# Attention and gated-weight FFN on eight cores: the products of Wvu and Wo spread over units of the first query block, and the last query norm moved into the attention

### Which function is being tuned?

```python
# x: (8, 2048, 1024), D 1024, 8 heads of 256, latent 64, H 4096
q  = (x @ Wq.T).reshape(b, t, 8, 256)
kv = x @ Wkv_down.T                              # (b, t, 64)
k  = (kv @ Wk_up.T).reshape(b, t, 8, 256)
v  = (kv @ Wv_up.T).reshape(b, t, 8, 256)
attn = softmax(einsum('bqhd,bkhd->bhqk', q, k) / 16)
out  = einsum('bhqk,bkhd->bqhd', attn, v).reshape(b, t, 2048) @ Wo.T
x = layernorm(x + out)
# FFN: weights carry a token-dependent product, scaled
h = gelu(x @ W1.T + scale * einsum('bsd,bhd->bsh', x, m1) + b1)
x = layernorm(x + h @ W2.T + scale * einsum('bsh,boh->bso', h, m2) + b2)
```

### What does the change do?

The halves of BT are made one matmul a unit: half i in four units in a row from unit 8, 15, 23, 30, 38, 45, 53 and 60, and evacuated in the unit after the fourth. The last query norm (qn 15) leaves the start of the attention: its two halves go through PY in units 3 and 5, their maxima in units 4 and 6, and the bias that needs them (used in the fourth query block only) after that; the maximum of norm 14 comes ahead of the evacuation of query 15. At the kernel's start, four conversions of the second x block move ahead of an evacuation on ScalarE and VectorE, and four more ahead of another. SyncE's program is unchanged.

```diff
-BT_U = {10: 0, 12: 1, 22: 2, 24: 3, 36: 4, 38: 5, 50: 6, 52: 7}
+BT_MM = {8 + 15 * p + 7 * half + j: (2 * p + half, j) for p in range(4) for half in range(2) for j in range(4)}
+BT_EV = {8 + 15 * p + 7 * half + 4: 2 * p + half for p in range(4) for half in range(2)}
...
+        def qn_half(k):
+            e.wait_ge(a_sqq, 16)
+            e.wait_ge(v_kt, 8)
+            e.wait_ge(v_qm, 15 + k)
+            e.matmul(PY[:], masks[:, k, :], SQ[:, 3, :], start=True, stop=True).then_inc(pe_qn)
...
             if n == 1:
-                e.wait_ge(v_qm, 16)
+                e.wait_ge(v_qm, 15)
...
-        def bt_half(p, half):
-            i = 2 * p + half
-            e.wait_ge(s_wo, 64 * (p + 1))
-            if i == 0:
-                e.wait_ge(s_wvu, 16)
-            ge(e, v_btv, i)
-            for j in range(4):
-                mm = e.matmul(PY[:], WVU[:, 4 * p + j, :], WO[:, j, half * 512:(half + 1) * 512],
-                              start=(j == 0), stop=(j == 3))
-            mm.then_inc(pe_bt)
+        def bt_mm(i, j):
+            p, half = divmod(i, 2)
+            if j == 0:
+                e.wait_ge(s_wo, 64 * (p + 1))
+                if i == 0:
+                    e.wait_ge(s_wvu, 16)
+                    e.wait_ge(v_qm, 17)
+                ge(e, v_btv, i)
+            mm = e.matmul(PY[:], WVU[:, 4 * p + j, :], WO[:, j, half * 512:(half + 1) * 512],
+                          start=(j == 0), stop=(j == 3))
+            if j == 3:
+                mm.then_inc(pe_bt)
...
         scores(0)
-        qn(15)
         scores(1)
...
-            if qi == 0 and u in BT_U:
-                bt_half(BT_U[u] // 2, BT_U[u] % 2)
+            if n in (3, 5):
+                qn_half((n - 3) // 2)
+            if n in BT_MM:
+                bt_mm(*BT_MM[n])
...
+        for c in range(4):
+            xq(1, c)
         q_evac(1)
         av(6)
         av(7)
-        for c in range(4):
-            xq(1, c)
         qm(0)
-        q_evac(2)
         for c in range(4, 8):
             xq(1, c)
+        q_evac(2)
...
+                if n == 15:
+                    qm(14)
                 q_evac(n)
-                qm(n - 1)
+                if n < 15:
+                    qm(n - 1)
...
-        qm(15)
-        e.wait_ge(v_qm, 16)
-        bias(4, slice(24, 32))
+        def qm_half(k):
+            e.wait_ge(pe_qn, 16 + k)
+            e.reduce_max(qmx[:, 30 + k:31 + k], PY[:], axis=AX.X).then_inc(v_qm)
+            if k == 1:
+                e.wait_ge(v_qm, 17)
+                bias(4, slice(24, 32))
...
-            if qi == 0 and u - 1 in BT_U:
-                btv(BT_U[u - 1])
+            if n in (4, 6):
+                qm_half((n - 4) // 2)
+            if n in BT_EV:
+                btv(BT_EV[n])
...
+        for c in range(4):
+            xa(1, c)
         q_evac(1)
         au(6)
         au(7)
-        for c in range(4):
+        for c in range(4, 8):
             xa(1, c)
         q_evac(2)
-        for c in range(4, 8):
-            xa(1, c)
         q_evac(3)
...
-            if qi == 0 and u - 1 in BT_U:
-                btu(BT_U[u - 1])
+            if n in BT_EV:
+                btu(BT_EV[n])
```

### What does the profiler show before the change?

The page is one execution under the profiler, slowest core; times in us unless marked ns, Lnnn a source line. Parts: engine busy times, 40 slices in busy tenths (PEclk is TensorE's granted clock), DMA queues, the critical chain, the costliest instruction groups (busy, mean ns, idle before and its releaser), DMA issues.

```text
span 1699.9 us, 22343 instructions; the slowest of 8 cores (1687.3 to 1699.9 us)
## 1 busy us (share of the span) xinstructions
PE 1567.5 (92%) x6556; PEld 1208.5 (71%) x6556; DVE 1224.7 (72%) x2046; ACT 843.1 (50%) x1002; POOL 57.0 (3%) x85
## 2 busy tenths in 40 slices
PE   6998998988988977979989999998989899999997
PEld 3665666756755755768878888886778788888885
DVE  2477788999999988765756676667766666676655
ACT  2456889899899886323213223325513213322324
POOL 0000000000000000001100000002010100000000
PEclk9999999999999999989999999999999999999999
DMA  9312322030030042547743323334447743322302
GB/s 266 112 50 75 106 57 63 8 121 14 7 107 14 8 145 59 150 130 193 131 118 104 85 70 84 98 115 139 127 100 191 132 114 89 88 86 79 88 25 100
DMA packets 77556, 163.45 MB, mean 96 GB/s; under 512 B 13144, under 2 KB 29528, under 8 KB 77312
## 3 DMA queue, kind: packets, MB, share of 16 engines
q1 hardware_dynamic: 68032, 128.43, 26.6%
q0 software_dynamic: 9408, 33.59, 8.4%
HBM read 145.06 MB, written 16.92 MB: 95 GB/s over the span
## 4 chain that ended last, share of the span: by engine, by line
PE 65%; DVE 10%; DMA 10%; ACT 7%; issue 7%; SPq 1%; DVEq 0%; ACTq 0%; POOL 0%; POOLq 0%
PE S L650 19%; PE P L680 13%; PE P L682 13%; PE S L538 4%; PE P L555 3%; PE P L557 3%; DVE EV L848 3%; DMA W2R<-w 3%; ACT ET L1205 3%; DMA e1b<-z1d 3%; ACT EU L1211 2%; PE P L568 2%; PE P L478 1%; PE P L480 1%; PE S L427 1%
## 5 line engine op out<-in xcount | busy, mean ns | idle before, releaser
L650 PE MATMUL S<-ZM,W1M 128*128 128x512 f32 x2048 | 474.6, 393 | 14.8 <-DVE HM L732 7.2
L650 PEld LDWEIGHTS S<-ZM,W1M 128*128 128x128 f32 x2048 | 388.7, 190 | 97.9 <-issue 16.6
L680 PE MATMUL P<-W2M,HM 128*128 128x512 f32 x1024 | 406.9, 397 | 26.0 <-DVE HM L732 25.7
L682 PE MATMUL P<-W2M,HM 128*128 128x512 f32 x1024 | 405.1, 396 | 0.0
L848 DVE TENSOR_TENSOR EV<-ET,EU 128x1024 fp32r<-128x1024 f32 x256 | 307.1, 1221 | 12.8 <-ACT EU L1211 1.0
L1205 ACT ACTIVATE ET<-S,nbias 128x1024 f32<-128x1024 f32 x256 | 283.3, 1118 | 27.2 <-PE S L538 26.3
L1120 ACT ACTIVATE W2M<-W2R 128x512 fp32r<-128x512 f32 x128 | 74.5, 625 | 383.2 <-PE P L682 318.1
L680 PEld LDWEIGHTS P<-W2M,HM 128*128 128x128 f32 x1024 | 196.8, 192 | 70.1 <-issue 29.0
L555 PE MATMUL P<-EU,KVT 128*128 128x512 f32 x512 | 206.7, 404 | 33.9 <-DVE EV L848 33.3
L682 PEld LDWEIGHTS P<-W2M,HM 128*128 128x128 f32 x1024 | 196.5, 192 | 41.0
L557 PE MATMUL P<-EV,KVT 128*128 128x512 f32 x512 | 201.3, 393 | 0.0
(11 more groups left out here) (112 smaller groups left out, 1245.5 us busy)
## 6 DMA issues: line engine op xcount, KB each, us to landing
W1R<-w SPq DMA_DIRECT2D x64, 512.0 KB, 3.6
W2R<-w SPq DMA_DIRECT2D x128, 256.0 KB, 4.4
WQ<-wq SPq DMA_DIRECT2D x16, 512.0 KB, 15.5
XW<-xT SPq DMA_DIRECT2D x16, 512.0 KB, 12.0
WO<-wo SPq DMA_DIRECT2D x16, 512.0 KB, 8.8
XT<-xtok SPq DMA_DIRECT2D x16, 512.0 KB, 7.6
z1d<-XT POOLq DMA_DIRECT2D x16, 512.0 KB, 3.1
E<-evd SPq DMA_DIRECT2D x64, 128.0 KB, 3.9
```

What stands on the lines that cost most here:

```text
L650: mm = e.matmul(ps[:, half * 512:(half + 1) * 512], W1M[m % 2][:, k, c, :], ZM[:, half, c, k, :], start=(c == 0 and k == 0), stop=(c == DC ...
L680: e.matmul(ps[:], HM[:, hs, 0, t * 128:(t + 1) * 128], W2M[tau % 2][:, k, 0, :], start=(k == 0), stop=False)
L682: mm = e.matmul(ps[:], HM[:, hs, 1, t * 128:(t + 1) * 128], W2M[tau % 2][:, k, 1, :], start=False, stop=(k == 3))
```

### What were the times without the change?

| | before |
|---|---|
| time, median of 3 | 1701.66 us (1699.83 to 1709.64) |
| profiled execution: time / span | 1701.47 us / 1699.9 us |
| PE busy | 1567.5 us (92%) |
| DVE busy | 1224.7 us (72%) |
| ACT busy | 843.1 us (50%) |
| ET exponential, L1205 | x256, mean 1118 ns |
| EU exponential, L1211 | x146, mean 1115 ns |
| EV difference, L848 | x256, mean 1221 ns |

### What was expected?

ScalarE was taken to set the first query block's pace, about 1.6 us a unit, except at product lumps; gains and VectorE's waits summed as 1701.7 - 10 + 28 = about 1719 us. Predicted 1718 us, range 1698 to 1732.

### Did it help?

New time over old: 1.011, so slower.

| | before | after |
|---|---|---|
| time, median of 7 | 1701.55 us (1698.4 to 1709.64) | 1716.9 us (1714.36 to 1732.42) |
| ratio after / before | | 1.011 (95% interval 1.0082 to 1.0138) |
| profiled execution, span of the slowest core | 1699.9 us (core 6) | 1715.5 us (core 4) |
| first EV difference, mean of 8 cores | 148.7 us | 141.1 us |
| reciprocal of unit 68, mean of 8 cores | 287.2 us | 304.3 us |

The change made the kernel about 15 us (1.1%) slower. The whole difference arises in the first query block: the attention starts 7.6 us earlier, but the way from the first EV difference to the reciprocal of unit 68 takes 163.2 instead of 138.6 us, so that the kernel after is 17.1 us behind there. At the last reciprocal it is 15.3 us behind, as it is at the end.

What follows compares the result with a forecast made beforehand.

Steps and rivals of the forecast that it cites:

- 12 us from a load's start to the reciprocal: First query block: VectorE's reciprocal comes 12 us after a load starts, where two to four units give 3 to 6 us.
- 28 us of waits in all: First query block: VectorE stops some 8, 7, 6 and 5 us at four reciprocals, 26 in all, plus perhaps 2 more.
- 7.7 us from a row written right behind a load to the next step: Denominators' round trip: a row written right behind a Wo load lets the next step start only 7.7 us later.
- The 2 us for the way back: Denominators' round trip: perhaps 2 us more of waits for the reciprocals' return.
- the rows' place behind the load in SyncE's one queue: SyncE's queue: three Wo loads and the x load start just ahead of the denominators' trips, whose rows are issued behind them.
- 4 for the spread products: First query block: splitting each product into four trims ScalarE's wait by an estimated 0.5 us for each of eight.
- about 4 for the norm taken out of the attention's start: Attention's start: moving the last norm gives back most of the 4.25 us ScalarE waited before its second exponential.
- 2 for the earlier conversions: Kernel's start: converting x earlier gains perhaps 2 us.

### Why was the prediction right?

The forecast was 1718 us and slower (the terms of its sum make 1719.7 us); 1716.9 us was measured.

- **Main cause.** The products now end in units 18, 33, 48 and 63 instead of 12, 24, 38 and 52. That frees the Wo buffer just when the softmax denominators make their trip through DRAM, so that 2 MB loads start ahead of the trip's small rows in SyncE's queue and share the DMA engines with them. VectorE then waited 8.5, 6.4, 3.8 and 3.5 us ahead of four reciprocals (22.1 us; 20.7 to 25.0 us over the eight cores), where it had waited for none of them before. That this is the cause shows in two runs that differ in unit numbers alone: with the products as lumps ending in the old units the kernel took 1701.1 us, with the same lumps moved so that the products end in units 18, 33, 48 and 63 it took 1726.7 us (the kernel before: 1710.4 us on that chip). With the later Wo loads left out of the changed kernel it took 1704.5 us, and only the wait behind the x tile's load was left.
- **The size of the waits.** The prediction took 12 us from a load's start to the reciprocal and 28 us of waits in all. Measured, the reciprocal came 10.5 to 11.3 us after the load's start on core 4 (9.6 to 12.4 us over the eight cores), and the waits ahead of the reciprocals were 22.5 us in the mean. The 12 us rested on 7.7 us from a row written right behind a load to the next step, in the kernel before. That row of the trace was misread: for 4.9 us of it SyncE waited for ScalarE's copy of the second row (done at 184.3 us), and from the issue of that row at 184.4 us the next step came 2.3 us later.

```profile
183.73 0.59 ACT L1120 ACTIVATE DT<-P 1x512 f32<-1x512 f32 x1
```

So the trace before did not show what a load costs a row behind it. In the changed kernel, where all rows are ready or nearly so, it is 6.0 to 6.9 us (core 4); that the term was nearly right was luck. The 2 us for the way back were no new cost: these waits were 0 to 2.2 us a core, and 0.5 to 2.6 us before the change.
- **The mechanism.** The prediction gave the rows' place behind the load in SyncE's one queue as the reason. That is a large part of it, but not all. In the first trip the rows were ready at 176.4 us and SyncE, waiting to issue the load first, issued them at 182.7 us. With the later Wo loads and the x tile issued from GpSimd's queue the kernel was 0.9 us slower than before, against 15.3 us with the change as it stands and 5.9 us faster without the later Wo loads: of some 21 us that these loads cost, about 14 went with the queue. At the reciprocal of unit 68 it is 12 of 25 us (304.3, 292.2 and 279.5 us, mean of eight cores). Both are estimates across two chips. The rest stays when another queue issues the loads, as the sharing of the DMA engines makes it, which the prediction did not name: a 4 KB row alone in SyncE's queue took 8.2 instead of 1.6 us, and 17.4 us of waits remained (core 0). It landed at 190.6 us, when the DMA share fell from 0.94 (188 to 190 us) to 0.06 (190 to 192 us). The Trainium skill, page "DMA: Bandwidth & Descriptors", section "Issuing engines are not separate DMA queues", says that transfers started by the sync or gpsimd engine run on the same 16 DMA engines and interleave there. The same page of the Trainium skill, section "Queues, rings and completion order", says that the write that signals a transfer's completion lands only after every earlier write of its DMA engine, across that engine's queues. The 8.2 us agrees with both; which of the two delayed the row, no run here shows.
- **The gains.** Forecast were 10 us: 4 for the spread products, about 4 for the norm taken out of the attention's start, 2 for the earlier conversions. Measured: the first exponential starts 3.65 us earlier (142.5 to 138.9 us, mean of eight cores), and the first EV difference follows it after 2.2 instead of 6.15 us, another 3.9 us; what part the norm has in this and what part the conversions was not told apart. About 1.5 us of it goes back, since the norm's work now stands in the attention's first units. The spreading gained 5.4 us where no Wo load was issued, and 1.3 us with the loads in their place, against the same lumps ending in the same units. That makes some 7 to 12 us.
- **What the sum left out.** On cores 0 to 3 the way from the first EV difference to the reciprocal of unit 68 grew by 25.1 us (138.8 to 163.9 us). Of this 22.9 us are the waits ahead of the reciprocals and 1.5 us the moved norm. The rest is slower running after the waits less the gain of the spreading: 2.1 less 1.3 us by way of the lumps moved to the late units, 6.2 less 5.4 us by way of the run without the later Wo loads; which pair holds in the changed kernel stays open. After each of the first two waits TensorE restarts at 0.50 of its clock (1.2 GHz) and runs so for 4.5 and about 6 us, which costs it an estimated 2 and 3 us, from the matmuls' start-to-start distance there (0.43 against 0.23 us). The prediction had no term for this. Waits smaller than forecast and a term left out nearly cancel; so the direction and the cause were foreseen, and that the total is right within 2 us is luck.

### What carries over to other kernels?

When work is spread or delayed, look at what its end releases: a load that starts some units later (here six to eleven) moves into whatever latency-bound transfer stands there, and the loss comes from the collision and not from the moved work. Before a small round trip that an in-order engine waits for, look in the DMA share of the profile for bulk transfers in the same microseconds, whatever queue issues them, and in the issuing queue for a load that stands ahead and waits for something later than the small rows do. Here the two good parts of the change (the earlier start, the spread products) were worth some 7 to 12 us and were outweighed by a start time that none of the changed lines names.

### What did the runs show of the hardware?

- With the 2 MB loads issued by GpSimd, a 4 KB transfer alone in SyncE's queue took 8.2 us while such a load moved; in the kernel before it took 1.6 us (median of three).
- With the load and the rows in SyncE's one queue, the rows of the first trip were issued 6.3 us after they were ready, and the trip's next step came 6.9 us after their issue.
- TensorE, without a matmul from about 185 us on, was granted the full clock until shortly before 188 us and 0.50 of it from there until about 198 us, 4.5 us after its matmuls had started again; a wait of VectorE of 8.5 us thus costs TensorE an estimated 2 us more than itself. After the third wait (3.8 us) the granted clock of the stretch stayed at 1.00. The length of VectorE's wait does not decide it alone: after the fourth (3.5 us), in which TensorE started no matmul from about 303 to 306.6 us, the clock fell to 0.50 once more (308 to 310 us).
